# A four-layer graph network on one core: constants and normalisation spread over GpSimd and ScalarE, the feed-forward's second product with its weights held, and the closing sum taken group by group

**Profiler page.** How to read it: one execution, slowest core, us unless ns; L and a number is a source line. 1 busy time by engine, 2 the same in 40 slices (tenths; PEclk the granted TensorE clock), 3 DMA queues, 4 the chain that set the end, 5 groups by cost and what they waited for, 6 DMA issues and landing times.

```text
span 3012.7 us, 43859 instructions
## 1 busy us (share of the span) xinstructions
PE 1973.6 (66%) x15969; PEld 1452.5 (48%) x15969; DVE 2323.8 (77%) x4243; ACT 701.8 (23%) x1392; POOL 1235.6 (41%) x1034
## 2 busy tenths in 40 slices
PE   3664999998979663333333333333368499989992
PEld 2543555555546442332323322222346398889882
DVE  7888655214999848888888888888643999999994
ACT  2212344101037310111111111111113244434440
POOL 0002000230004017777777777777763000007993
PEclk8885999997989855555555555555568699999996
DMA  2001211141311014555555555455530000000001
GB/s 47 0 1 44 79 78 77 50 177 65 154 39 45 8 43 136 155 149 155 148 148 151 150 149 155 143 150 146 148 95 6 1 2 2 2 2 24 2 2 43
DMA packets 156714, 238.73 MB, mean 79 GB/s; under 512 B 68034, under 2 KB 85076, under 8 KB 154125
## 3 DMA queue, kind: packets, MB, share of 16 engines
q10 hardware_dynamic: 58176, 105.93, 10.9%
q0 software_dynamic: 32576, 59.60, 8.3%
q1 hardware_dynamic: 65805, 71.03, 7.0%
HBM read 152.80 MB, written 83.65 MB: 78 GB/s over the span
## 4 chain that ended last, share of the span: by engine, by line
PE 36%; POOL 29%; DVE 17%; issue 12%; DMA 4%; ACT 1%; POOLq 0%; SPq 0%; ACTq 0%; DVEq 0%
POOL shared L629 21%; POOL T L657 8%; PE bank L814 7%; PE bank L1076 5%; PE bank L1069 4%; PE bank L938 4%; PE bank L817 3%; DVE sort_memory L1527 3%; DVE sort_memory L1528 2%; PE bank L790 2%; DMA shared<-table,idx 2%; PE bank L713 2%; PE bank L715 1%; DMA idx<-m_dram 1%; PE bank L1052 1%
## 5 line engine op out<-in xcount | busy, mean ns | idle before, releaser
L629 POOL DMA_INDIRECT shared<-table,idx x808 | 814.0, 1007 | 407.9 <-issue 236.8
L897 PE MATMUL bank<-ident,shared 128*128 128x128 f32 x808 | 225.2, 434 | 666.6 <-DMA shared<-table,idx 666.6
L657 POOL DMA_INDIRECT T<-row_scan,last_row x50 | 259.8, 5196 | 727.8 <-DMA row_scan<-T 713.2
L897 PEld LDWEIGHTS bank<-ident,shared 128*128 128x128 f32 x808 | 144.5, 217 | 747.2 <-DMA shared<-table,idx 743.4
L1803 DVE TENSOR_TENSOR_SCAN shared<-shared,bank 128x512 f32<-128x512 f32 x202 | 258.5, 1280 | 171.1 <-PE bank L897 106.0
L1076 PE MATMUL bank<-shared,R 128*128 128x216 f32 (+1 forms) x1500 | 344.3, 360 | 0.0
L1256 ACT ACTIVATE shared<-bank 128x512 f32<-128x512 f32 x202 | 120.7, 597 | 944.8 <-PE bank L905 943.2
L2023 DVE TENSOR_TENSOR R<-R,doubled_memory 99x1368 bf16<-99x1368 bf16 x350 | 300.5, 859 | 0.0
L1069 PE MATMUL bank<-R 99*128 99x75 bf16 x6300 | 279.7, 200 | 24.8 <-issue 14.4
L1069 PEld LDWEIGHTS bank<-R 99*128 99x128 bf16 x6300 | 256.2, 99 | 73.8 <-issue 47.7
L1352 ACT ACTIVATE shared<-bank 128x450 f32<-128x450 f32 x350 | 195.9, 563 | 297.7 <-PE bank L1069 296.2
(11 more groups left out here) (370 smaller groups left out, 3132.8 us busy)
## 6 DMA issues: line engine op xcount, KB each, us to landing
shared<-restart_max ACTq DMA_DIRECT2D x202, 256.0 KB, 3.7
scan<-shared ACTq DMA_DIRECT2D x202, 256.0 KB, 3.3
shared<-count_dram SPq DMA_DIRECT2D x10, 2812.5 KB, 9.8
count_dram<-shared SPq DMA_DIRECT2D x7, 2812.5 KB, 8.5
shared<-table,idx POOLq DMA_INDIRECT x808, 3.4
idx<-m_dram SPq DMA_DIRECT2D x202, 2.0 KB
T<-keep_rows SPq DMA_DIRECT2D x2, 1575.0 KB, 6.9
row_scan<-T SPq DMA_DIRECT2D x12, 256.0 KB, 3.5
```

The source lines that it names most:

```text
L629: pool.indirect_dma_start(rows[:, s, j, :], None, table_dram, bass.IndirectOffsetOnAxis(ap=idx[s][:, j:j + 1], axis=0))\
L657: pool.indirect_dma_start(whole_rows[:, t, :], None, row_scan, bass.IndirectOffsetOnAxis(ap=last_row[:, t:t + 1], axis=0))\
L897: mm = pe.transpose(bank[s][:, j:512:4], rows[:, s, j, :], ident[:, :])
```

**Timings so far.**

| what | us |
|---|---|
| time, median of 3 (3009.45 to 3013.31) | 3013.02 |
| the profiled execution's own time | 3014.52 |
| its span | 3012.7 |
| busy: TensorE / VectorE / GpSimd / ScalarE | 1973.6 / 2323.8 / 1235.6 / 701.8 |
| stretch 2225 to 2270 (update and first norm of layer 2): TensorE / VectorE busy, granted clock | 29.93 / 27.39, 0.65 |
| stretch 2270 to 2330 (feed-forward): the same | 58.31 / 12.82, 0.95 |
| stretch 2733 to 2935 (weighted counts): TensorE / VectorE / GpSimd busy | 197.14 / 202.00 / 201.87 (one gather) |
| stretch 2935 to 3013 (the end): TensorE / VectorE / GpSimd busy | 20.66 / 39.25 / 26.95 (25 gathers) |

**Task.**

```python
edge_index = stack([src, dst])                         # 3125 nodes, 103125 edges, 128 features
x = layernorm(x + L0(x))   # two complex layers: h = crelu(h @ W.T + b); out = w[0]*h + sum_k w[1+k]*h[nbrs[:, k]] + eb
x = layernorm(x + L1(x))   # GCN: relu(normalised sum of h[row]), layer norm with gamma and beta, + x
x = layernorm(x + L2(x))   # below
x = layernorm(x + L3(x))   # weighted, normalised sum of (x @ W)[col]

def L2(x):
    h = x @ W_in_w + W_in_b
    max_diff = segment_max(h[src] - h[dst], dst)       # 0 where a node has no edge
    h = concatenate([h, max_diff]) @ W_upd_w + W_upd_b
    h = h @ W_out_w + W_out_b
    x = layer_norm(x + h, ln1_g, ln1_b)
    f = gelu(x @ ffn1_w + ffn1_b) @ ffn2_w + ffn2_b    # 128 -> 512 -> 128
    return layer_norm(x + f, ln2_g, ln2_b)
```

**Change tried.**

- The scalars w are computed by GpSimd, and the fourteen scaled identities are written by ScalarE after its first-layer copies; VectorE does neither.
- The chunk load and the codes made from it come before the row tests and the `restart` list.
- The feed-forward starts group by group behind the first norm; one turning of weights (w0) moves in among the groups; the root of the degrees moves behind the feed-forward.
- The second product holds the weights, gives 512 columns (`fT`), has its bias added by ScalarE on the way out, and four transposes turn it back to rows.
- In the two layer norms with gain, shift and a residual, ScalarE does all 25 subtract-and-multiply tiles; in the very last norm, twelve of the 25.
- The closing sum waits for the gathered rows of each group instead of all, and multiplies and adds them tile by tile, after the differences.

```diff
+            # GpSimd
+            pool.wait_ge(loaded["t"], 64)
+            pool_do(pool.tensor_scalar(s_(ARG), tv[:, 0:2], root, None, ALU.mult))
...
+            pool_do(pool.tensor_scalar(s_(TMP + 2), s_(W1I), -1.0, None, ALU.mult))
+            pool.nop().then_inc(coefs_known, 1)
             # ScalarE, behind the first layer's copies
+            act.wait_ge(coefs_known, 1)
+            for l in range(2):
+                for c, w in enumerate((W1R, W1I, TMP + 2, W1R, W0R, W0I, TMP)):
+                    act.activation(coef[l][:, c, :], ident[:, :], ACT.Copy, scale=sc[:, w + l:w + l + 1]).then_inc(coef_ready, 1)
             # VectorE
-            dve.wait_ge(loaded["t"], 64)
-            step(dve.tensor_scalar(s_(ARG), tv[:, 0:2], root, None, ALU.mult))
...
-            for l in range(2):
-                for c, w in enumerate((W1R, W1I, TMP + 2, W1R, W0R, W0I, TMP)):
-                    step(dve.tensor_scalar(coef[l][:, c, :], ident[:, :], sc[:, w + l:w + l + 1], None, ALU.mult))
-            dve.memset(above[:, :], 0).then_inc(coef_ready, 1)
+            step(dve.memset(above[:, :], 0))

             # TensorE
-            turn_weights("w0", weights_stage[0], whole_weights_loaded, 16)
             pe.wait_ge(loaded["ffn"], 32)
+            turn_normed(0)
             hidden(0)
+            turn_normed(1)
             for g in range(G):
                 if g + 1 < G:
                     hidden(g + 1)
+                if g + 2 < G:
+                    turn_normed(g + 2)
+                if g == W0_AFTER:
+                    turn_weights("w0", weights_stage[0], whole_weights_loaded, 16)
                 pe.wait_ge(a_taken, AJ["ffn1", g, FFN // P - 1] + 1)
-                b = v_bank(("f", g))
-                for t in tiles(g):
-                    o = b[:, (t % 4) * P:(t % 4 + 1) * P]
-                    for c in range(FFN // P):
-                        pe.matmul(o, hid[g % 2][:, c, (t % 4) * P:(t % 4 + 1) * P], w_ffn2[:, c, :], start=c == 0, stop=False)
-                    mm = pe.matmul(o, ones[0:1, :], vrow[0:1, VROW["f2b"], :], start=False, stop=True)
-                mm.then_inc(v_ready, 1)
+                b = a_bank(("fT", g))
+                for c in range(FFN // P):
+                    mm = pe.matmul(b[:, 0:GW[g]], w_ffn2[:, c, :], hid[g % 2][:, c, 0:GW[g]], start=c == 0, stop=c == FFN // P - 1)
+                mm.then_inc(a_ready, 1)
+                if g:
+                    rows_of_ffn(g - 1)
+            rows_of_ffn(G - 1)
+            def rows_of_ffn(g):
+                pe.wait_ge(a_taken, AJ["fT", g] + 1)
+                b = v_bank(("f", g))
+                for t in tiles(g):
+                    mm = pe.transpose(b[:, (t % 4) * P:(t % 4 + 1) * P], cols_of(T3, t), ident[:, :])
+                mm.then_inc(v_ready, 1)
             # ScalarE
+            take(("fT", g), T3[:, gcols(g)], ACT.Identity, GW[g], bias=col("f2b"))
+            def normalize_tiles(source, target, shared=False):
+                scaled_by[0] += 1
+                act.wait_ge(scales_ready, scaled_by[0])
+                for g in range(G - 1 if shared else G):
+                    for t in tiles(g)[2:4] if shared else tiles(g):
+                        normed_tile = act.activation(target[:, t, :], source[:, t, :], ACT.Identity, bias=st[:, 4, t:t + 1],
+                                                     scale=st[:, 1, t:t + 1])
+                    normed_tile.then_inc(tiles_normed, 1)

             # VectorE, layer norm
+                    dve.scalar_tensor_tensor(st[:, 4, :], st[:, 0, :], -1.0, st[:, 1, :], ALU.mult, ALU.mult).then_inc(scales_ready, 1)
                 for g in range(G):
-                    for t in tiles(g):
+                    if plus is not None:
+                        by_act[0] += 1
+                        dve.wait_ge(tiles_normed, by_act[0])
+                    own = tiles(g) if not shared or g == G - 1 else tiles(g)[0:2]
+                    for t in own if plus is None else ():
                         last = dve.tensor_scalar(target[:, t, :], source[:, t, :], st[:, 0, t:t + 1], st[:, 1, t:t + 1],
                                                  ALU.subtract, ALU.mult)
...
             # VectorE, the closing sum
-            add_whole_rows(1)
+            step(dve.memset(T4[:, N:NP], 0.0))
             for a, b, groups in ((0, split_at, WG + split_at // WRC + 1), (split_at, N, 2 * WG)):
                 dve.wait_ge(wz_taken, groups)
                 dve.tensor_tensor(T4[:, a:b], T3[:, a + 1:b + 1], T3[:, a:b], ALU.subtract).then_inc(differences, 1)
             for g in range(G):
+                dve.wait_ge(node_rows_landed[g], 2 * 16 * len(tiles(g)))
+                for t in tiles(g):
+                    last = dve.scalar_tensor_tensor(whole_rows[:, t, :], whole_rows[:, t, :], row_of[:, 3, t:t + 1],
+                                                    R2[:, t, :], ALU.mult, ALU.add)
+                step(last)
                 take(("agg3", g), lambda b: dve.tensor_tensor(grows(R3, g), b, grows(whole_rows, g), ALU.add))
...
-            layer_norm(R3, X, x_next)
+            layer_norm(R3, X, x_next, shared=True)
```

More of the change, by code:

```diff
@@ L177, in gnn_kernel @@
         COL = {k: i for i, k in enumerate(("b1r", "b1i", "eb1r", "eb1i", "b2r", "b2i", "eb2r", "b_in", "b_upd",
-                                           "f0", "f1", "f2", "f3"))}
+                                           "f0", "f1", "f2", "f3", "f2b"))}
         vrow = sb("vrow", [1, 4, P])
-        VROW = {k: i for i, k in enumerate(("l1_b", "b_in", "b_out", "f2b"))}
+        VROW = {k: i for i, k in enumerate(("l1_b", "b_in", "b_out"))}
         vb = sb("vb", [P, 6, P])
@@ L309, in gnn_kernel @@
         ajobs += [("mdT", 0)] + [job for g in range(G) for job in ([("mdT", g + 1)] if g + 1 < G else []) + [("uT", g)]]
-        ajobs += [("yT", g) for g in range(G)]
-        ajobs += [("w0", j) for j in range(-(-MT // 4))]
-        ajobs += [("ffn1", g, c) for g in range(G) for c in range(FFN // P)]
+        ajobs += [("yT", 0)] + [("ffn1", 0, c) for c in range(FFN // P)] + [("yT", 1)]
+        for g in range(G):
+            ajobs += [("ffn1", g + 1, c) for c in range(FFN // P)] if g + 1 < G else []
+            ajobs += [("yT", g + 2)] if g + 2 < G else []
+            ajobs += [("w0", j) for j in range(-(-MT // 4))] if g == W0_AFTER else []
+            ajobs += [("fT", g)]
         ajobs += [("w1", j) for j in range(-(-MT // 4))]
@@ L415, in gnn_kernel @@
         table_stored = sem("table_stored")
-        ends_landed = [sem(f"ends_landed{g}") for g in range(G)]
+        node_rows_landed = [sem(f"node_rows_landed{g}") for g in range(G)]
         x_next = sem("x_next")
@@ L445, in _ @@
                              ffn1_b[c * P:(c + 1) * P].rearrange("(p o) -> p o", o=1)).then_inc(loaded["vectors"], 16)
-            for k, v in (("l1_b", L1_b), ("b_in", b_in), ("b_out", b_out), ("f2b", ffn2_b)):
+            for k, v in (("l1_b", L1_b), ("b_in", b_in), ("b_out", b_out)):
                 sp.dma_start(vrow[:, VROW[k], :], v.rearrange("(o f) -> o f", o=1)).then_inc(loaded["vectors"], 16)
@@ L458, in _ @@
             sp.dma_start(first_dram, firsts[:, :]).then_inc(firsts_stored, 16)
+            sp.wait_ge(neighbours_stored, 16)
+            sp.dma_start(chunk_nbr[0:MP, :].rearrange("p (t e) -> p t e", t=MT),
+                         m_dram[0:CHUNKS0 * CE].rearrange("(t p e) -> p t e", p=MP, e=CE)).then_inc(chunks_loaded, 16)
             sp.wait_ge(nodes_stored, 16)
@@ L606, in _, with pool_do, s_ @@
             pool.tensor_copy(iota_bf[:, :], iota_f[:, :]).then_inc(consts_ready, 1)
+            pool_steps = [0]
+            def pool_do(ins):
+                pool_steps[0] += 1
+                ins.then_inc(pool_step, 1)
+                pool.wait_ge(pool_step, pool_steps[0])
+            def s_(c, n=2):
+                return sc[:, c:c + n]
+            root = float(LEAVES) ** 0.5
+            pool.wait_ge(loaded["t"], 64)
+            pool_do(pool.tensor_scalar(s_(ARG), tv[:, 0:2], root, None, ALU.mult))
@@ new lines, in _ @@
+            pool_do(pool.tensor_scalar(s_(ARG + 2), s_(ARG), PI / 2, None, ALU.add))
+            pool_do(pool.tensor_scalar(s_(B_), tv[:, 2:4], root, None, ALU.mult))
+            pool_do(pool.tensor_scalar(s_(TMP, 4), s_(ARG, 4), 1.0 / (2 * PI), None, ALU.mult))
+            pool_do(pool.tensor_copy(sci[:, :], s_(TMP, 4)))
+            pool_do(pool.tensor_copy(s_(TMP, 4), sci[:, :]))
+            pool_do(pool.tensor_scalar(s_(MAG, 4), s_(TMP, 4), TWO_PI_HI, None, ALU.mult))
+            pool_do(pool.tensor_tensor(s_(ARG, 4), s_(ARG, 4), s_(MAG, 4), ALU.subtract))
@@ new lines, in _ @@
+            pool_do(pool.tensor_scalar(s_(MAG, 4), s_(TMP, 4), TWO_PI_LO, None, ALU.mult))
+            pool_do(pool.tensor_tensor(s_(ARG, 4), s_(ARG, 4), s_(MAG, 4), ALU.subtract))
+            pool_do(pool.tensor_scalar(s_(TMP, 4), s_(ARG, 4), PI, -2 * PI, ALU.is_gt, ALU.mult))
```

(97 more changed lines are left out.)

65 lines of the change are left out of this document (10 added, 55 removed).

**Outcome.** The edit saved 2.4% of the run time.

| | before | after |
|---|---|---|
| time, median of 4 | 3012.73 us (3009.45 to 3013.31) | 2940.45 us (2937.72 to 2943.73) |
| span of the profiled execution | 3012.7 us | 2936.4 us |
| busy TensorE / VectorE / ScalarE / GpSimd | 1973.6 / 2323.8 / 701.8 / 1235.6 | 1951.4 / 2297.9 / 734.9 / 1254.0 |

The ratio is 0.9764, with a 95% interval from 0.975 to 0.9778: 72.3 us faster. VectorE gave up 26 us of work, ScalarE took 33 and GpSimd 18, but the busy sums don't explain the gain; the chain of waits does.

What follows compares the result with a forecast made beforehand. The chain of waits was taken as the bound, with long stages bound by TensorE or GpSimd's edge gathers unchanged. Savings of 24 + 2 + 12 + 10 + 9 = 57 us gave 2956 us, range 2936 to 2976.

Steps and rivals of the forecast that it cites:

- the five stretches: Closing sum, last norm, feed-forward, two gained norms and the work ahead of the sort, all on the chain of waits.
- the feed-forward: TensorE's feed-forward stage: an earlier start and a second product with weights held were to save 12 us in all.
- The closing sum: Passes behind the last gathered row: done group by group, about 7 us stay behind the landing and 24 us go.
- The feared rival: VectorE's tile-by-tile sums hold up GpSimd's gathers; with slow GpSimd arithmetic, about 3025 us; chance of slower 0.02.
- both of its terms: In the feed-forward: second product 1.1 us less in each of six groups, and an early start partly lost; 12 us together.
- The second term: Feed-forward starting at the first normed group (2256, not 2275.3), part lost to work formerly before it and a lower clock.
- The norms: Two gained norms: 1.12 us of each group's work leaves VectorE, less ScalarE's start-up; 5 us each, 10 together.
- The last norm: Very last norm of 6.49 us, shared between VectorE and ScalarE: 2 us saved.
- Ahead of the sort: VectorE loses fourteen identity writes (4 us) and some thirty small steps (perhaps 6); 9 us counted.
- its allowance: Ahead of the sort: GpSimd and ScalarE may deliver coefficients late for the first turning, leaving 9 us.
- steps that it had at nothing: The reordering after the sort, counted as nothing since ScalarE still waits for the list behind the row tests.

**Why the prediction was right in direction and wrong in the size of one term.**

The forecast was 2956 us with a range from 2936 to 2976; 2940.45 us was measured. The direction and the five stretches held, but 57 us had been forecast and 72.3 came. 13 us of the difference are one term, the feed-forward.

**What set the outcome.** Two stretches made 48 of the 76 us by which the profiled spans differ. In the feed-forward the path from the end of the output product to the last turned weights went from 85.3 to 60.3 us. At the end, the path from the first of the closing gathers, the long one, to the last norm went from 62.9 to 39.7 us. Undoing each on the chip gave it back: with the feed-forward started late and its second product in the old form that stretch took 86.9 us and the kernel 2968.70 us, and with the closing sum put back behind the last gather its path took 63.1 us and the kernel 2964.77 us.

**The closing sum: 24 us forecast, 23.2 by the traces, 23.4 by experiment.** VectorE had nothing to do while the last 24 tiles of rows were gathered at 1.25 us each, and then 31 us of work that needed only one group of rows at a time. Done group by group, nearly all work of five groups hides behind the arrivals; what stays behind the start of the last gather went from 33.9 to 8.6 us, 25.3 less. The feared rival, that VectorE's passes would hold the gathers up, took 2.1 us of that back: with the sum behind the last gather the 24 gathers take 30.0 us, and beside VectorE's passes 32.1. Nearly all of it, 1.7 us, comes from the pass over the differences, which now runs beside a gather, and only 0.4 from the tile-by-tile passes that the forecast named. So the size came out right by two misses of 1 to 2 us that cancel.

**The feed-forward: 12 us forecast, 24.9 measured. This step failed, in both of its terms.** The forecast had a second product of 5.87 us a group shrink by 1.1 us, to 3.70 plus 1.05 for four transposes. It shrank by 2.0, to 3.44 plus 0.44. With only the second product's old form put back the kernel took 2957.65 us and the stretch was 14.3 us longer, 13.0 after taking off 1.3 us of a first product that happened to run longer at the low clock; the forecast had 6.7. The price of the transposes was one of the low clock: in the kernel before, the four transposes of a group that take 1.05 us on the chain (2231.32 to 2232.37) stand where the granted clock was 0.50, in the output product's stage. At the full clock between two products of 512 columns four transposes added 0.44 us to the chain. The old form did not merely run many short products: it had 200 matmul records for the products and 50 for the bias rows, each with its own weight load, where the new one has 56 and 25 for the transposes. The busy time by group of instructions, before and then after:

```profile
L1052 PE MATMUL bank<-w_ffn,shared 128*128 128x128 f32 x200 | 28.3, 285 | 0.0
...
L1053 PE MATMUL bank<-vrow,ones 1*128 1x128 f32 x50 | 12.1, 321 | 0.0
```

```profile
L1129 PE MATMUL bank<-shared,w_ffn 128*128 128x512 f32 x48 | 21.7, 595 | 0.0
L1093 PE MATMUL bank<-ident,T 128*128 128x128 f32 x25 | 3.9, 275 | 0.0
```

The columns behind the names are busy us, mean ns of one, and idle before. The bias rows alone are 12.1 us busy, about half of the new product. ScalarE now adds the bias in the copy out, 0.69 us a group beside TensorE's next product. About 1.0 of the 13.0 us is the first product, 3.44 us a group behind the long products and 3.70 behind the short ones. How the rest divides between bias rows and short passes was not tested alone.

The second term was the early start. The first normed group exists 13.4 us before the last (2255.97 and 2269.35). The forecast left about 5 us for it, and gave the rest away to transposes that formerly ran before the stretch and to the lower granted clock. Held back until all groups were normed, the changed kernel took 2956.81 us and its stretch was 14.8 us longer, 13.4 after taking off a longer first product. So the early start is worth all of the 13.4 us. Of what the forecast took off, the new order of the turnings and of the root costs 1.7 us: so much longer than in the kernel before was the stretch with the late start and the old product together. The low clock took 1.5 us: the first product began at the lower of the two levels and took 5.2 us for eight records, where the kernel before, with nineteen turnings ahead of it at a granted clock of 0.50, needed 7.27 for sixteen. Held back, it began at the lower level too and took 6.6.

**The norms: 10 us forecast, 10.2 by the traces, 10.8 by experiment.** The 1.04 us a group for four tiles left VectorE. ScalarE needs longer for a tile, 478 ns against VectorE's 343, but its tiles lie behind VectorE's three passes of 0.7 us. The Trainium skill, page "ScalarE: Activation LUTs", section "What ACT_TABLE_LOAD costs", gives 186 ns plus 0.833 ns an element, and about 93 ns for each scale or bias that is read from a column; for 128 columns with both, an estimate from these figures is 479 ns, and the trace agrees with 478.

**The last norm: 2 us forecast, 1.1 measured.** The forecast halved the work as if both engines were equally fast. In an even split ScalarE finishes last: its twelve tiles run from 2926.56 to 2931.29, 478 ns for one against VectorE's 343, and VectorE waits for it before its last tile.

**Ahead of the sort: 9 us forecast, 10.0 by the traces, and partly by luck.** The sort starts 13.3 us earlier, more than the 10 us that the forecast had counted before its allowance, and 3.2 of that are lost again in steps that it had at nothing. The forecast allowed for late coefficients at the first turning; none were late, the first turning came 13.3 us earlier like the sort's start (66.68 and 53.41). The keys begin 5.3 us earlier (16.42 and 11.10), and what lies between them and the sort takes 3.4 us instead of 11.4. But the sort itself takes 1.6 us longer (230.3 and 231.9), and so does the way from its end to the one-hots (22.74 and 24.38), where the order was changed; the forecast had this change as nothing. With the scalars back on VectorE the sort starts as in the kernel before (29.60 and 29.75) and the one-hots come 2.1 us later, 1.8 of them behind the sort: that is the new order alone. The chunk's codes no longer wait for the row tests, yet VectorE now waits 6.2 us for a store and a load in series with nothing to do, and the list that the one-hots also wait for is stored last, 3.95 us in full view.

**What to carry to other kernels.**

- A product that holds short activation tiles and streams 128 weight columns pays a weight load for each short pass, and a bias row pays one more. Holding the weights, streaming 512 columns, adding the bias in the copy out and turning back with transposes took 13 us off a stretch of 75 here; price transposes where they will stand, at the granted clock that is to be expected there (0.44 us for four here, and 1.05 in a row at half the clock).
- Where an engine hands over groups, let the next stage start at the first group, and let a closing pass take groups as they land; in the feed-forward the gain was the whole 13.4 us between the first and the last group, with the low clock at either start, and in the closing sum 23 us beside 30 us of gathers.
- Moving a wait earlier is worth something only if the engine has work in between and nothing else that the same consumer needs moves later.

**What the runs showed of the hardware.**

**The clock fell at another moment of the same work.** The row products of the second layer are the same work in both kernels, but ran longer at the full clock after the change. TensorE's busy time and granted clock (the column after GpSimd's) in two stretches of that stage, before and then after:

```profile
726.40:729.00 2.60, 2.60 (x13) 1.87 (x14) 0.00 (x0) 0.46 (x2) 0.00 (x0) 1.00 0.03 6
730.00:757.00 27.00, 27.00 (x75) 18.70 (x76) 14.36 (x30) 0.00 (x0) 0.00 (x0) 0.50 0.00 0
```

```profile
715.30:721.00 5.70, 5.70 (x28) 4.03 (x28) 2.58 (x5) 0.44 (x2) 0.00 (x0) 1.00 0.01 3
722.00:744.00 22.00, 22.00 (x63) 15.04 (x62) 11.61 (x24) 0.00 (x0) 0.00 (x0) 0.50 0.00 0
```

TensorE is busy throughout, and drops from 2.4 to 1.2 GHz (1.00 and 0.50 of full speed) in the middle of it, 2.9 us into the row products before and 5.8 us after. The stage, with the turnings ahead of it, became 2.6 us shorter (38.3 to 35.7). The update and output products of the third layer became 3.5 us shorter (2208.14 to 2250.47 before, 2187.69 to 2226.55 after); the granted clock was 0.82 from 2208 to 2244.4 before and 0.93 from 2188 to 2220 after. Both stages do the same work in both kernels, and their 6.1 us are part of the 76.3 us by which the profiled spans differ. Why the clock falls where it does is open.

**A gather waited for a pass of VectorE, twice.** The first gather of the closing rows is a single record of 206.8 us from 2679.86 (206.2 from 2733.13 in the kernel before). It ends 0.8 us after VectorE's last one-hot pass (2885.80 and 2886.63). The next gather starts at 2886.93 beside VectorE's pass over the differences and takes 2.63 us; it too ends 0.8 us after that pass (2888.74 and 2889.56). The others take 0.94 to 1.10 us.

```profile
2885.91 2.83 DVE L2127 TENSOR_TENSOR T<-T 128x2560 f32<-128x2560 f32 x1
```

With the whole closing sum, this pass with it, put behind the last gather, the same gather took 0.96 us, so for the 2.63 us the cause is shown. No run here took the one-hots away, so for the 206.8 us it is not. The Trainium skill, page "SBUF — State Buffer", section "SBUF: two separate sides", says that VectorE and GpSimd share a pair of ports as a lock that one instruction holds whole, VectorE's in a two-port mode or, against a GpSimd instruction that reads SBUF, with two inputs in SBUF, and that whoever comes second waits for the end. The trace agrees in its timing: one-hots and differences are passes with two inputs, and each held gather ends 0.8 us after them. The tile-by-tile passes of 0.35 us each slowed the gathers beside them by 0.4 us in all.
